# The expert layer of a Perceiver block: dense over all experts, or routed in 39 tiles of 128 slots

### Which function is being tuned?

```python
def _L0_ffn_ref(x, Wg, W1, b1, W2, b2):
    D_MODEL, D_FF, N_EXPERTS, TOP_K = (128, 512, 8, 2)
    xs = x.reshape(-1, x.shape[-1])                      # 2048 x 128
    gate_logits = xs @ Wg
    weights, sel = jax.lax.top_k(gate_logits, TOP_K)
    weights = jax.nn.softmax(weights.astype(jnp.float32), axis=1)
    h = jax.nn.relu(jnp.einsum('td,edf->etf', xs, W1) + b1[:, None, :])
    out_e = jnp.einsum('etf,efd->etd', h, W2) + b2[:, None, :]
    picked = out_e[sel, tok[:, None]]
    return jnp.einsum('tk,tkd->td', weights, picked)
x = x + _L0_xattn_ref(ctx_1024, ctx_1024, _layernorm(x), mask, ...)
x = x + _L0_attn_ref(_layernorm(x), ...)
x = x + _L0_ffn_ref(_layernorm(x), ...)
```

### What was edited?

The expert layer computes only the picked pairs of token and expert. At the start a DRAM array `routed` (eight experts, 2,048 slots each, rows of 130 floats, 8.5 MB) is filled with a blank row. In the memory stage each group's picks are ranked per expert (`rank`, `place`), and GpSimd scatters each token's row to its two slots by indirect DMA. After the last group a table of 39 tiles (first slot, expert) is made; 39 is the most that 4,096 pairs in tiles of 128 slots can need. For each tile SyncE loads 128 rows to `xt`, three buffers deep; TensorE transposes them, multiplies by the expert's W1 as the moving operand (one 512-column matmul, the address from a register), transposes the hidden rows in four blocks, and multiplies by W2 in four 128-column matmuls; ScalarE and VectorE evacuate; GpSimd scatters the result by indirect DMA to `pairs` in DRAM. At the end `pairs` is read back and the two results of each token are weighted and added. The diff is cut to its core.

```diff
+NT = 2 * TOK // P + E - 1
...
+        routed = nc.dram_tensor("routed", (E * SLOTS, ROW), F32, kind="Internal").ap()
+        pairs = nc.dram_tensor("pairs", (2 * TOK + 2, D), F32, kind="Internal").ap()
...
+            sp.wait_ge(s_tiles, 1)
+            sp.wait_ge(s_routed, 16 * 2 * TILES)
+            sp.wait_ge(g["tile_done"], 1)
+            for j in range(NT):
+                r = sp.value_load(row_t[0:1, j:j + 1], min_val=0, max_val=(E - 1) * SLOTS + (SLOTS - P))
+                s = j % 3
+                if j >= 3:
+                    sp.wait_ge(s_xTp, j - 2)
+                    sp.wait_ge(s_ys, j - 2)
+                sp.dma_start(xt[s][:], routed[bass.ds(r, P), :]).then_inc(s_xt[s], 16)
+            for s in range(3):
+                sp.wait_ge(s_sent[s], 16 * ((NT - s + 2) // 3))
+            for gi in range(GROUPS):
+                if gi >= 2:
+                    sp.wait_ge(s_accd, gi - 1)
+                sp.dma_start(yp[gi % 2][:], pairs[2 * LANES * P * gi:2 * LANES * P * (gi + 1), :].rearrange(
+                    "(j p k) d -> p j k d", p=P, k=2)).then_inc(s_ypin[gi % 2], 16)
+                if gi >= 1:
+                    sp.wait_ge(s_accd, gi)
+                    sp.dma_start(out[(gi - 1) * LANES * P:gi * LANES * P, :].rearrange("(j p) d -> p j d", p=P),
+                                 acc[(gi - 1) % 2][:]).then_inc(s_outs[(gi - 1) % 2], 16)
+            sp.wait_ge(s_accd, GROUPS)
+            sp.dma_start(out[(GROUPS - 1) * LANES * P:, :].rearrange("(j p) d -> p j d", p=P),
+                         acc[(GROUPS - 1) % 2][:]).then_inc(s_outs[(GROUPS - 1) % 2], 16)
...
+            def scatter(k):
+                pool.wait_ge(g["slots_ready"], k + 1)
+                for u in range(LANES):
+                    for rank in range(2):
+                        pool.indirect_dma_start(
+                            routed, bass.IndirectOffsetOnAxis(ap=slot_i[:, k, rank * LANES + u:rank * LANES + u + 1], axis=0),
+                            xs[:, LANES * k + u, :], None).then_inc(s_routed, 16)
...
+            scatter(GROUPS - 2)
+            scatter(GROUPS - 1)
+            for j in range(NT):
+                pool.wait_ge(s_ys, j + 1)
+                pool.indirect_dma_start(pairs, bass.IndirectOffsetOnAxis(ap=dest[j % 3][:], axis=0), ys[j % 3][:], None)\
+                    .then_inc(s_sent[j % 3], 16)
...
+            def rank(k):
+                pe.wait_ge(g["hits_ready"], k + 1)
+                h = hits[:].rearrange("p j e -> p (j e)")
+                pe.matmul(bank[1][:, 0:LANES * E], tris[:], h, start=True, stop=False)
+                pe.matmul(bank[1][:, 0:LANES * E], ones[:], seen[:].unsqueeze(1).to_broadcast([P, LANES, E]), start=False, stop=False)
+                for back in range(1, LANES):
+                    mm = pe.matmul(bank[1][:, back * E:LANES * E], ones[:], h[:, 0:(LANES - back) * E],
+                                   start=False, stop=(back == LANES - 1))
+                mm.then_inc(g["rank_psum"], 1)
+
+            def group(gi, routing):
...
-                def up_proj(e):
-                    for c in range(FC):
-                        k = FC * E * gi + FC * (e - 1) + c
-                        if e > 0:
-                            pe.wait_ge(s_hV if c % 2 else s_hA, 16 * gi + 2 * (e - 1) + c // 2 + 1)
-                        elif not first:
-                            pe.wait_ge(s_hV if c % 2 else s_hA, 16 * gi)
-                        pe.matmul(HB[c][:], w1[:, e, c * P:c * P + P], xn2T[:, bass.ds(gi * 512, 512)],
-                                  start=True, stop=True).then_inc(s_h1, 1)
-
-                def down_proj(e):
-                    pe.wait_ge(s_hA, 16 * gi + 2 * e + 2)
-                    pe.wait_ge(s_hV, 16 * gi + 2 * e + 2)
-                    if e >= 2:
-                        pe.wait_ge(s_acc, E * gi + e - 1)
-                    elif not first:
-                        pe.wait_ge(s_acc, E * gi)
-                    for j in range(LANES):
-                        for c in range(FC):
-                            mm = pe.matmul(YB[e % 2][:, j * P:j * P + P], hT[e % 2][c][:, j * P:j * P + P], w2[:, e, c, :],
-                                           start=(c == 0), stop=(c == FC - 1))
-                    mm.then_inc(s_y, 1)
...
+            rank(GROUPS - 1)
+            pe.wait_ge(g["slots_ready"], GROUPS)
+            pe.wait_ge(g["tile_done"], 1)
+            pe.matmul(bank[0][:, 0:E], ones[:], seen[:], start=True, stop=True).then_inc(g["total_psum"], 1)
+
+            XB, HB, TB2, YB = bank[0:2], bank[2:4], bank[4:6], bank[6:8]
+
+            def turn_x(j):
+                pe.wait_ge(s_xt[j % 3], 16 * (j // 3) + 16)
+                if j >= 2:
+                    pe.wait_ge(s_xTs, j - 1)
+                pe.transpose(XB[j % 2][:, 0:P], xt[j % 3][:, 0:D], ident[:]).then_inc(s_xTp, 1)
+
+            def up_proj(j):
+                e = pe.value_load(expert_t[0:1, j:j + 1], min_val=0, max_val=E - 1)
+                pe.wait_ge(s_xTs, j + 1)
+                if j >= 2:
+                    pe.wait_ge(s_hs, j - 1)
+                pe.matmul(HB[j % 2][:], xT[j % 2][:], w1[:, bass.ds(e, 1), :].rearrange("p a f -> p (a f)"),
+                          start=True, stop=True).then_inc(s_hr, 1)
+
+            def turn_h(j):
+                pe.wait_ge(s_hs, j + 1)
+                if j >= 1:
+                    pe.wait_ge(s_hA, j)
+                    pe.wait_ge(s_hV, j)
+                for c in range(FC):
+                    mm = pe.transpose(TB2[c // 2][:, (c % 2) * P:(c % 2) * P + P], hs[j % 2][:, c * P:c * P + P], ident[:])
+                mm.then_inc(s_hT, 1)
+
+            def down_proj(j):
+                e = pe.value_load(expert_t[0:1, j:j + 1], min_val=0, max_val=E - 1)
+                pe.wait_ge(s_hA, j + 1)
+                pe.wait_ge(s_hV, j + 1)
+                if j >= 2:
+                    pe.wait_ge(s_ys, j - 1)
+                for c in range(FC):
+                    mm = pe.matmul(YB[j % 2][:, 0:P], (hA, hV)[c // 2][j % 2][:, c % 2, :],
+                                   w2[:, bass.ds(e, 1), c, :].rearrange("p a d -> p (a d)"), start=(c == 0), stop=(c == FC - 1))
+                mm.then_inc(s_yp, 1)
+            pe.wait_ge(s_tiles, 1)
+            turn_x(0)
+            turn_x(1)
+            up_proj(0)
+            up_proj(1)
+            turn_h(0)
+            for j in range(NT):
+                if j + 2 < NT:
+                    turn_x(j + 2)
+                    up_proj(j + 2)
+                down_proj(j)
+                if j + 1 < NT:
+                    turn_h(j + 1)
...
+            for dst, src in ((wg, Wg), (b1_s, b1), (w1, W1), (w2, W2), (b2_s[:].rearrange("p e d -> p (e d)"),
+                                              b2.rearrange("e d -> (e d)").partition_broadcast(P))):
+                act.dma_start(dst if dst not in (wg, b1_s, w1, w2) else dst[:], src).then_inc(s_ffn, 16)
+            act.wait_ge(s_blank, 1)
+            act.wait_ge(s_pool, NPOOL["blank"])
+            act.dma_start(routed.rearrange("(p r) c -> p r c", p=P), blank[:].unsqueeze(1).to_broadcast([P, E * SLOTS // P, ROW])).then_inc(s_fill, 16)
...
+            def evac_x(j):
+                act.wait_ge(s_xTp, j + 1)
+                if j >= 2:
+                    act.wait_ge(s_hr, j - 1)
+                act.activation(xT[j % 2][:], bank[j % 2][:, 0:P], ACT.Copy).then_inc(s_xTs, 1)
+
+            def rows(j):
+                act.wait_ge(s_hr, j + 1)
+                if j >= 2:
+                    act.wait_ge(s_hT, j - 1)
+                act.activation(hs[j % 2][:], bank[2 + j % 2][:], ACT.Copy).then_inc(s_hs, 1)
+            evac_x(0)
+            evac_x(1)
+            rows(0)
+            rows(1)
+            for j in range(NT):
+                e = act.value_load(expert_t[0:1, j:j + 1], min_val=0, max_val=E - 1)
+                act.wait_ge(s_hT, j + 1)
+                if j >= 2:
+                    act.wait_ge(s_yp, j - 1)
+                for c in range(2):
+                    ins = act.activation(hA[j % 2][:, c, :], bank[4][:, c * P:c * P + P], ACT.Relu,
+                                         bias=b1_s[:, bass.ds(e, 1), c:c + 1].rearrange("p a b -> p (a b)"))
+                ins.then_inc(s_hA, 1)
+                if j + 2 < NT:
+                    evac_x(j + 2)
+                    rows(j + 2)
...
+            def place(k, v):
+
+                dve.wait_ge(g["rank_psum"], k + 1)
+                v.step(dve.tensor_reduce(ghits[:], hits[:].rearrange("p j e -> p e j"), AX.X, ALU.add))
+                v.link(dve.tensor_tensor(place_s[:].rearrange("p j e -> p (j e)"), bank[1][:, 0:LANES * E], ebase[:], ALU.add))
+                v.step(dve.tensor_tensor(seen[:], seen[:], ghits[:], ALU.add))
+                v.link(dve.tensor_tensor(ptmp[:], onehot[:], place_s[:].unsqueeze(1).to_broadcast([P, 2, LANES, E]), ALU.mult))
```

(194 more changed lines are left out.)

60 lines of the change are left out of this document (27 added, 33 removed).

### What does the profiler show before the change?

The page is one execution under the profiler, slowest core; times in us unless marked ns, Lnnn a source line. Parts: engine busy times, 40 slices in busy tenths (PEclk is TensorE's granted clock), DMA queues, the critical chain, the costliest instruction groups (busy, mean ns, idle before and its releaser), DMA issues.

```text
span 1148.0 us, 20964 instructions
## 1 busy us (share of the span) xinstructions
PE 934.6 (81%) x6354; PEld 661.7 (58%) x6354; DVE 742.9 (65%) x1968; ACT 504.7 (44%) x1636; POOL 210.6 (18%) x235
## 2 busy tenths in 40 slices
PE   1788888888888888888853968858788799999998
PEld 0455555555555555555532857748667476767676
DVE  3677877776777776787766578687795433333333
ACT  1666665665665665665542434343333211111121
POOL 7301110110110110110123815509040000000000
PEclk9899999999999999999985988879889799999999
DMA  5322212212212212211200000000000000000000
GB/s 197 96 73 72 59 48 72 61 47 72 69 38 72 72 36 72 72 47 61 72 22 1 1 2 0 0 0 0 0 0 0 0 1 10 1 10 0 9 0 9
DMA packets 19453, 42.20 MB, mean 37 GB/s; under 512 B 2592, under 2 KB 14272, under 8 KB 19168
## 3 DMA queue, kind: packets, MB, share of 16 engines
q1 hardware_dynamic: 18720, 37.62, 11.1%
q10 hardware_dynamic: 576, 4.22, 1.0%
q0 software_dynamic: 128, 0.02, 0.0%
HBM read 40.80 MB, written 1.05 MB: 36 GB/s over the span
## 4 chain that ended last, share of the span: by engine, by line
PE 56%; DVE 28%; issue 8%; POOL 3%; DVEq 2%; DMA 2%; ACT 0%; SPq 0%; POOLq 0%
PE bank L632 10%; PE bank L454 10%; PE bank L644 10%; PE bank L548 6%; DVE mx L867 6%; PE bank L468 5%; DVE nlold L923 5%; PE bank L461 2%; DVE pT L886 2%; PE bank L541 2%; DMA x_all<-in_x 1%; PE bank L582 1%; DVE nl L916 1%; DVEq L876 1%; PE bank L510 1%
## 5 line engine op out<-in xcount | busy, mean ns | idle before, releaser
L689 ACT ACTIVATE pr<-bank,mx 128x399 f32<-128x399 f32 (+1 forms) x518 | 217.5, 430 | 201.2 <-DVE mx L867 201.1
L454 PE MATMUL bank<-kTm,qbd 128*128 128x404 f32 x518 | 230.6, 540 | 0.0
L461 PEld LDWEIGHTS bank<-ident,pr 128*101 128x101 f32 x1024 | 137.0, 170 | 159.7 <-issue 103.2
L461 PE MATMUL bank<-ident,pr 128*101 128x128 f32 x1024 | 160.2, 280 | 83.2 <-DVE pT L886 67.7
L867 DVE TENSOR_REDUCE mx<-bank 128x1 f32<-128x404 f32 x259 | 146.1, 572 | 104.7 <-PE bank L454 104.5
L363 POOL TENSOR_TENSOR qbd<-qT,head 128x1024 f32<-128x1024 f32 x34 | 64.7, 1903 | 481.6 <-PE bank L454 466.1
L644 PEld LDWEIGHTS bank<-w,hT 128*128 128x128 f32 x1024 | 118.7, 192 | 13.4 <-issue 13.4
L632 PE MATMUL bank<-xn2T,w 128*128 (+1 forms) x256 | 120.5, 618 | 0.0
L644 PE MATMUL bank<-w,hT 128*128 128x128 f32 x1024 | 118.8, 275 | 0.0
L792 ACT ACTIVATE hT<-bank,b_s 128x512 f32<-128x512 f32 x64 | 44.0, 687 | 163.5 <-PE bank L632 163.5
L689 ACT ACTIVATION_READ_ACCUMULATOR pr<-bank,mx 128x1 f32 x518 | 106.1, 205 | 0.0
(11 more groups left out here) (275 smaller groups left out, 1343.3 us busy)
## 6 DMA issues: line engine op xcount, KB each, us to landing
hk<-in_ctxT SPq DMA_DIRECT2D x34, 598.5 KB, 3.7
cw<-in_ctxT SPq DMA_DIRECT2D x34, 202.0 KB, 2.4
mk<-in_mask SPq DMA_DIRECT2D x34, 202.0 KB, 3.3
w<-in_W ACTq DMA_DIRECT2D x2, 2048.0 KB, 11.7
out<-acc SPq DMA_DIRECT2D x4, 256.0 KB, 2.3
mask<-in_mask SPq DMA_DIRECT2D x1, 149.6 KB, 17.0
b2bd<-in_b POOLq DMA_DIRECT2D x4, 4.0 KB, 6.0
wq<-in_WqT SPq DMA_DIRECT2D x1, 64.0 KB, 11.4
```

The costliest lines, as they stand in the source:

```text
L454: pe.matmul(EB[p][:, 0:W], qbd[s][:, 2 * p:2 * p + 2, :], kTm[s][:], start=True, stop=True).then_inc(s_E, 1)
L461: mm = pe.transpose(TB[p % 2][0:KS, r * P:r * P + P], pr[p % 4][:, r * KS:r * KS + KS], ident[:])
L689: ins = act.activation(pr[p % 4][:, lo:hi], EB[p][:, lo:hi], ACT.Exp, bias=mx[s][:, p:p + 1], accum_out=mx[s][:, k * PAIRS + p:k * PAIRS + ...
```

### How fast was the old version?

| | before |
|---|---|
| median time | 1149.7 us (three runs, 1148.55 to 1153.9) |
| the profiled execution | 1148.0 us from the first to the last instruction (its span) |
| TensorE matmul busy | 934.6 us, 81% |
| VectorE busy | 742.9 us, 65% |
| ScalarE busy | 504.7 us, 44% |
| GpSimd busy | 210.6 us, 18% |
| mean granted TensorE clock | 0.931 |
| TensorE busy, 1000 to 1148 us | 140.2 of 148 us, granted clock 0.97 |

### What was expected?

The prediction took a full load-to-result round per tile to bound the expert stage: 895 us to the memory stage's end, + 8 + 15 + 304 (39 x 7.8) + 17 = about 1239 us; predicted 1238 us, range 1175 to 1295.

### Faster or slower?

Change in run time: +11.8%.

| | before | after |
|---|---|---|
| median time | 1151.8 us (four runs, 1148.55 to 1154.14) | 1286.91 us (four runs, 1284.2 to 1289.76) |
| ratio | | 1.1183 (95% interval 1.1151 to 1.1216) |
| span of the profiled execution | 1148.0 us | 1286.2 us |
| TensorE matmul busy | 934.6 us, 81% | 890.9 us, 69% |
| mean granted clock | 0.931 | 0.835 |

The account below looks back on a forecast made before the run.

Parts of the forecast that it names:

- a round through DRAM per tile: Tile loop: load of tile j+2 waits for tile j-1's result, so each of 39 tiles takes 7.8 us, 304 us in all.
- TensorE's 2.5 us per tile: Expert tiles: one 512-column matmul, four 128-column ones and five transposes take 2.5 us, 97 us for 39 tiles, formerly 239.
- way to the other side: Expert stage: loads run ahead, a tile costs 3.5 us, kernel ends at about 1070 us; chance of over 0.5% faster 0.07.
- VectorE's order: Tile loop: VectorE's queue has the relus ahead of the result, putting the hidden rows' transposes, 0.5 us, into every tile's time.
- The load: Tile loop: DMA wait for a tile's slot rows, about 2.5 us from issue to release, taken from the store.
- the steps beside it: Per tile: hidden transposes 0.5, relus, destination and result 1.1, slot-row transpose 0.3, evacuation 0.35, two layers 0.9 us each.
- The clock: Tile loop: gaps of about 4 us lower TensorE's clock to 1.2 GHz, so 7.8 us per tile is taken, not 6.5.
- the base: Tile loop: the whole chain of steps for one tile at full clock, about 6.5 us.
- The 2.4 us: Tile loop: time added per tile when its matmuls run at the low clock level, 2.4 us.
- Start and memory stage: Before the expert stage: ranking and the 8.5 MB blank fill add 8 us.
- The head: Between memory stage and tiles: last picks, their eight scatters and the tile table take 15 us.
- The tail: After the tiles: last scatter, reading the pairs back and storing take 17 us.

### Why was the prediction right, and which terms were mis-sized?

The forecast was slower, 1238 us in a range of 1175 to 1295. The kernel takes 1286.91 us against 1151.8 us. Direction and mechanism held; the sum was 48 us short, and the time lies near the upper end of the range.

**The main cause: a round through DRAM per tile.** The forecast said that TensorE's work falls to 2.5 us per tile, but that the load of tile j+2 waits for the result of tile j-1 while TensorE needs it ahead of the rest of tile j, so that each of the 39 tiles holds a load, two layers, two sets of transposes and all evacuations in a row. That is what the trace shows: 329.5 us for the tiles, 8.45 us each against the 7.8 forecast, and TensorE waiting about 3.4 us for slot rows in each round. With six buffers in place of three for the slot rows, and nothing else changed, the tiles took 144.6 us and the kernel 1096.74 us, 5% less than before the change; with four, 1099.07 us. So the slower time was due to the look-ahead of the loads, not to routing as such. TensorE's 2.5 us per tile held too: with six buffers and the clock at 1.00 it was busy 80.2 of 110 us, 2.5 us of each 3.5. The forecast's way to the other side (the loads run ahead, 3.5 us per tile, about 1070 us) is this case; its profiled execution took 1099.0 us, 27 us over the parts of that sum: 8.2 at the start and in the memory stage, 6.7 ahead of the tiles, 7.6 in the tiles (3.7 us each) and 4.5 behind them. The Trainium skill, Perfetto Trace Analysis, section "Optimization Strategy", says that one gap that keeps coming back on the engine that should be busy can mean too few buffers for the next tile; the trace agrees, with a gap of 3.4 us ahead of each transpose of slot rows, of which four buffers left 2.1 us in all.

**VectorE's order.** The forecast counted the hidden rows' transposes and the relus into the round, since VectorE's queue has them ahead of the result that frees the buffer. With the result put first, the kernel took 1219.1 us, 68 us less. That step held.

**The load, and the steps beside it.** The load was put at 2.5 us from issue to release, as for the 256 KB output stores; these 65 KB took 1.8 us (issue 1104.54, transpose 1106.35). The Trainium skill, DMA: Bandwidth & Descriptors, "Anatomy of one DMA", gives about 2.0 us of fixed cost for a transfer issued by GpSimd; this trace has 2.2 us to landing for GpSimd's scatters of results, which agrees, and 1.8 us for SyncE's loads, a little under it. The load term was 0.7 us too high, and the other steps of the round were 0.8 us too low together: at full clock the stretch from the relus to the next load's issue took 1.4 us and not 1.1, the hidden transposes up to the relus 0.8 and not 0.5, the transpose and evacuation of slot rows 0.85 and not 0.65; the two layers took 0.9 to 1.0 us each, as forecast. That the two misses cancel is luck.

**The clock: the term that missed most.** The forecast had 6.5 us per round at full clock, put 2.4 us on a round whose matmuls all run at 1.2 GHz, and took about half of that: 7.8 us. With TensorE kept busy in the gap by unused matmuls the same round took 6.6 us at a granted clock of 1.00 and the kernel 1217.77 us, so the base came out right as a sum. The 2.4 us were right as well: with VectorE's order changed, TensorE's steps of a round ran at 1.2 GHz throughout and took 5.4 us against 3.0 at full clock; but the clock's cost in the changed kernel was 1.8 us per tile and not 1.3. There the granted clock was 0.67, and the first layer ran at 1.2 GHz in round after round (2.07 us for its two records against 1.12). Together with the 0.1 us per tile by which the base was low this is 25.5 us (329.5 against 304).

**The smaller terms, all too low.** Start and memory stage: 8 us forecast, 18.7 us measured (10.1 and 8.6). With the 8.5 MB fill issued later the kernel took 1277.95 us: the fill's traffic had made the first window's load late by 12 us, and the attention ended at 604.8 us and not 592.7. Moving the first sixteen of GpSimd's scatters out of the memory stage changed nothing there (223.3 us for three groups either way), so its extra time has another cause, the added ranking and copies or the granted clock (0.82 there against 0.85 before the change), and which of them stays open. The head, between the last logits and the first transpose of slot rows, was 21.7 us and not 15: 7.7 us from the last logits (913.6) to the first scatter of these picks (921.3), 9.9 us for the eight scatters at 0.96 us each with 0.30 us between them, 4.1 us for their landing and the first load. The tail, from the last result on, was 21.4 us and not 17; nothing took it apart. These make up the rest: 10.7 + 6.7 + 25.5 + 4.4 = 47.3 us over the forecast's 1239.

### What carries over to other kernels?

When a resident operand becomes one that is loaded per tile, write down which result frees the buffer and what each in-order queue has ahead of it; if TensorE's queue asks for tile j+2 before finishing tile j, three buffers that are freed by the result are one too few, and the whole latency stands in every tile (1286.91 us with three, 1099.07 with four). Count the round at both clock levels (6.6 us and, with the 2.4 us on top, about 9 here), because the gap that the round makes can also lower the clock: with the gap filled the granted clock rose from 0.67 to 1.00. A large fill at the start is not free though nothing waits for it: here its traffic delayed a load that TensorE did wait for, and the kernel paid 9 us.

### What was not expected of the hardware?

The clock stayed low beside gaps that were short. With VectorE's order changed TensorE waited only 1.68 us for the load and 0.45 us for the evacuation in a round of 7.24 us, and the granted clock was 0.65. With six buffers it waited 0.96 us in each 3.57 us, and with the filled gap 0.70 and 0.52 us in each 6.7 us, and both had 1.00; no run shows what decides between these cases. Adding 12 unused matmuls per tile made the changed kernel 69 us faster, since the matmuls on the path then ran at 2.4 GHz; taking the wait for the load away was worth 190 us.
